# Scratch of the VectorE affine and twist moved out of the matmul banks, weights loaded in 512-wide pieces

### What is the reference?

```python
def _twist(x):
    o_r, o_i, p_r, p_i = jnp.split(x, 4, axis=-1)
    return jnp.concatenate([p_r, -p_i, -o_r, o_i], axis=-1)
...
gf = _global_net(x.mean(axis=1, keepdims=True), ...)
out = x
for _ in range(3):
    tf = _coupling_net(out, ...)   # 1024->1024->512->256 with GELU, ->1 with sigmoid
    combined = 0.7 * gf + 0.3 * tf
    coupling = 0.1 + adaptive_range * (combined - 0.5) * 2.0
    out = out + coupling * _twist(out)
...
x = x + 0.5 * _L0_ffn_ref(_layernorm(x), ...)
x = x + _L0_attn_ref(_layernorm(x), ...)      # causal linear attention with memory
x = x + 0.5 * _L0_ffn_ref(_layernorm(x), ...)
```

### What was edited?

The products of the affine and of the twist go to pAB's second bank and to two new SBUF tiles, twt0 and twt1, and no longer to pH and pG; the fourth product reuses pAB's bank after the first addition, so the order within each half is m0 m1 m2 a0 m3 a1 a2 a3. Neither operation waits for or sets the slots of pH and pG any more; the affine waits for the slot of pAB. To make room, the weights' staging buffer is 512 wide, no longer 1024, and `emit_weight_load` loads and casts pieces of at most 512 columns. `emit_weight_load` also serves other stages, where weights are at most 512 wide.

```diff
--- before.py
+++ after.py
@@ -375,33 +375,39 @@
         def emit_weight_load(blk, dram_ap, sb_tile, nkt, M, wstage, s_wld2, s_wcast,
                              use_scalar=False):
             for kt in range(nkt):
-                n = wslot_cnt.get(id(wstage), 0)
-                wslot_cnt[id(wstage)] = n + 1
-                slot = n % 2
-                sw = s_wld2[slot]
-                free_at = wslot_free.get((id(wstage), slot))
-
-                @blk.sync
-                def _(q, kt=kt, slot=slot, free_at=free_at, sw=sw):
-                    if free_at is not None:
-                        q.wait_ge(s_wcast.h, free_at)
-                    q.dma_start(out=wstage[:, slot, 0:M],
-                                in_=dram_ap[kt * 128:(kt + 1) * 128, 0:M])\
-                        .then_inc(sw.h, 16)
-                sw.v += 16
-
-                eng = GS(blk) if use_scalar else GV(blk)
-
-                @eng
-                def _(e, kt=kt, slot=slot, sw=sw, ld=sw.v):
-                    e.wait_ge(sw.h, ld)
-                    if use_scalar:
-                        i = e.copy(out=sb_tile[:, kt, 0:M], in_=wstage[:, slot, 0:M])
-                    else:
-                        i = e.tensor_copy(out=sb_tile[:, kt, 0:M], in_=wstage[:, slot, 0:M])
-                    i.then_inc(s_wcast.h, 1)
-                s_wcast.v += 1
-                wslot_free[(id(wstage), slot)] = s_wcast.v
+                for c0 in range(0, M, 512):
+                    cw = min(512, M - c0)
+                    n = wslot_cnt.get(id(wstage), 0)
+                    wslot_cnt[id(wstage)] = n + 1
+                    slot = n % 2
+                    sw = s_wld2[slot]
+                    free_at = wslot_free.get((id(wstage), slot))
+
+                    @blk.sync
+                    def _(q, kt=kt, c0=c0, cw=cw, slot=slot, free_at=free_at,
+                          sw=sw):
+                        if free_at is not None:
+                            q.wait_ge(s_wcast.h, free_at)
+                        q.dma_start(out=wstage[:, slot, 0:cw],
+                                    in_=dram_ap[kt * 128:(kt + 1) * 128,
+                                                c0:c0 + cw])\
+                            .then_inc(sw.h, 16)
+                    sw.v += 16
+
+                    eng = GS(blk) if use_scalar else GV(blk)
+
+                    @eng
+                    def _(e, kt=kt, c0=c0, cw=cw, slot=slot, sw=sw, ld=sw.v):
+                        e.wait_ge(sw.h, ld)
+                        if use_scalar:
+                            i = e.copy(out=sb_tile[:, kt, c0:c0 + cw],
+                                       in_=wstage[:, slot, 0:cw])
+                        else:
+                            i = e.tensor_copy(out=sb_tile[:, kt, c0:c0 + cw],
+                                              in_=wstage[:, slot, 0:cw])
+                        i.then_inc(s_wcast.h, 1)
+                    s_wcast.v += 1
+                    wslot_free[(id(wstage), slot)] = s_wcast.v
 
         def emit_ln(blk, x3, pC, pAB, pR, sems, want_out=None, te_pre=None):
             s_te, s_ve, s_sc = sems
@@ -905,7 +911,9 @@
                 xnp = Ep(nc.sbuf_tensor(tag + "xnp", [128, 2, DT, T], BF16))
                 x_sb2 = Ep(nc.sbuf_tensor(tag + "xsb2", [128, 2, DT, T], F32))
                 crow_bf = Ep(nc.sbuf_tensor(tag + "crow", [1, 2, T], BF16))
-                wstage = Ep(nc.sbuf_tensor(tag + "wst", [128, 2, D], F32))
+                twt0 = Ep(nc.sbuf_tensor(tag + "twt0", [128, T], F32))
+                twt1 = Ep(nc.sbuf_tensor(tag + "twt1", [128, T], F32))
+                wstage = Ep(nc.sbuf_tensor(tag + "wst", [128, 2, 512], F32))
                 if final_output:
                     outtok = Ep(nc.sbuf_tensor(tag + "otok", [128, 2, D], F32))
 
@@ -1065,27 +1073,28 @@
                         def _(v, slot=slot, b=b, ab=ab_done):
                             v.wait_ge(s_te.h, ab)
                             outf_slot[b % 2].wait(v)
-                            for ps_ in pHs + pGs:
-                                ps_.wait(v)
+                            pABs.wait(v)
                             v.tensor_copy(out=b_sb[:, :], in_=pR[:, 1, :])
+                            tq = [pAB[:, 1, :], twt0[:, :], twt1[:, :],
+                                  pAB[:, 1, :]]
                             for half in range(2):
-                                for j in range(4):
+                                def do_m(j):
                                     dt = half * 4 + j
-                                    ptmp = (pH if j < 2 else pG_)[:, j % 2, :]
-                                    v.tensor_tensor(out=ptmp, in0=xbuf(b)[:, dt, :],
+                                    v.tensor_tensor(out=tq[j],
+                                                    in0=xbuf(b)[:, dt, :],
                                                     in1=pR[:, 0, :], op=ALU.mult)
-                                for j in range(4):
+
+                                def do_a(j):
                                     dt = half * 4 + j
-                                    ptmp = (pH if j < 2 else pG_)[:, j % 2, :]
-                                    i = v.tensor_tensor(out=out_f[:, b % 2, dt, :],
-                                                        in0=ptmp, in1=b_sb[:, :],
-                                                        op=ALU.add)
+                                    return v.tensor_tensor(
+                                        out=out_f[:, b % 2, dt, :],
+                                        in0=tq[j], in1=b_sb[:, :], op=ALU.add)
+                                do_m(0); do_m(1); do_m(2); do_a(0); do_m(3)
+                                do_a(1); do_a(2); i = do_a(3)
                             i.then_inc(s_ve.h, 1)
                         s_ve.v += 1
                         aff_done = s_ve.v
                         pRs.set(s_ve)
-                        for ps_ in pHs + pGs:
-                            ps_.set(s_ve)
 
                         @blk.scalar
                         def _(s, b=b, af=aff_done):
@@ -1239,29 +1248,28 @@
                         @blk.vector
                         def _(v, b=b, cyc=cyc, cr=crep_done):
                             v.wait_ge(s_te.h, cr)
-                            for ps_ in pHs + pGs:
-                                ps_.wait(v)
                             srcq = [2, 3, 0, 1]
                             sgn = [ALU.add, ALU.subtract, ALU.subtract, ALU.add]
+                            tq = [pAB[:, 1, :], twt0[:, :], twt1[:, :],
+                                  pAB[:, 1, :]]
                             for rnd in range(2):
-                                for q_ in range(4):
+                                def do_m(q_):
                                     dts = 2 * srcq[q_] + rnd
-                                    ptmp = (pH if q_ < 2 else pG_)[:, q_ % 2, :]
-                                    v.tensor_tensor(out=ptmp,
+                                    v.tensor_tensor(out=tq[q_],
                                                     in0=xnp[:, b % 2, dts, :],
                                                     in1=pAB[:, 0, :], op=ALU.mult)
-                                for q_ in range(4):
-                                    ptmp = (pH if q_ < 2 else pG_)[:, q_ % 2, :]
-                                    i = v.tensor_tensor(
+
+                                def do_a(q_):
+                                    return v.tensor_tensor(
                                         out=out_f[:, b % 2, 2 * q_ + rnd, :],
                                         in0=out_f[:, b % 2, 2 * q_ + rnd, :],
-                                        in1=ptmp, op=sgn[q_])
+                                        in1=tq[q_], op=sgn[q_])
+                                do_m(0); do_m(1); do_m(2); do_a(0); do_m(3)
+                                do_a(1); do_a(2); i = do_a(3)
                             i.then_inc(s_ve.h, 1)
                         s_ve.v += 1
                         twist_done = s_ve.v
                         pABs.set(s_ve)
-                        for ps_ in pHs + pGs:
-                            ps_.set(s_ve)
 
                         st8[(b, "tw")] = twist_done
                         st8[(b, "rdy")] = ("ve", twist_done)
```

### What did one profiled run look like?

One profiled execution on the slowest core, in us unless ns is written; L12 is line 12 of the kernel. 1 busy time (PEld: TensorE's weight loads), 2 busy tenths in 40 slices (PEclk: granted clock), 3 DMA queues, 4 the chain that ended last, 5 costly groups with the idle time before them and its releaser, 6 DMA issues. The chain is left out here.

```text
span 5433.2 us, 34930 instructions; the slowest of 8 cores (5388.6 to 5433.2 us)
## 1 busy us (share of the span) xinstructions
PE 2680.8 (49%) x10855; PEld 1121.3 (21%) x10855; DVE 1709.1 (31%) x2383; ACT 1259.3 (23%) x1457; POOL 222.4 (4%) x203
## 2 busy tenths in 40 slices
PE   1111164554545635765765765743145546354554
PEld 0000021221212212322322322310012222122222
DVE  3222323323233231431431331425432332423323
ACT  1111132232322313013114113111123223132231
POOL 0000000000000002112012012000000000000000
PEclk7555577777777868888889888875567778677787
DMA  3433300100100022132132132132210010100000
GB/s 103 129 128 131 120 0 16 47 0 31 32 16 16 0 85 53 47 93 53 31 103 53 35 99 53 36 104 77 66 62 0 16 47 0 44 18 16 16 0 31
DMA packets 356483, 272.81 MB, mean 50 GB/s; under 512 B 271285, under 2 KB 273361, under 8 KB 356306
## 3 DMA queue, kind: packets, MB, share of 16 engines
q1 hardware_dynamic: 356306, 270.59, 16.7%
HBM read 192.96 MB, written 77.59 MB: 50 GB/s over the span
## 5 line engine op out<-in xcount | busy, mean ns | idle before, releaser
L206 PE MATMUL p1pH<-p1xnp,p1cw 128*128 128x512 bf16 x1536 | 386.2, 418 | 267.9 <-DVE p1outf L97 265.8
L206 PE MATMUL p4pH<-p4xnp,p4cw 128*128 128x512 bf16 x1536 | 388.5, 420 | 213.9 <-DVE p4outf L97 210.4
L206 PE MATMUL ptr<-idf,x0t 128*128 128x128 f32 x256 | 57.9, 397 | 444.3 <-DMA x0t<-hs 345.3
L206 PEld LDWEIGHTS p1pH<-p1xnp,p1cw 128*128 128x128 bf16 x1536 | 159.9, 106 | 499.3 <-issue 353.5
L206 PEld LDWEIGHTS p4pH<-p4xnp,p4cw 128*128 128x128 bf16 x1536 | 160.6, 106 | 447.0 <-issue 302.6
L97 DVE TENSOR_SCALAR p4crow<-row,c 1x512 bf16<-1x512 f32 x24 | 12.8, 533 | 749.5 <-ACT row L97 749.5
L97 DVE TENSOR_SCALAR p1crow<-row,c 1x512 bf16<-1x512 f32 x24 | 12.8, 533 | 743.4 <-ACT row L97 743.4
L206 PE MATMUL pA_<-xn_p,wq_strip 128*128 128x512 bf16 x512 | 137.0, 420 | 169.2 <-DVE xn_p L97 108.0
L97 ACT ACTIVATE p4h<-p4pH,b1c 128x512 bf16<-128x512 f32 x192 | 132.3, 689 | 355.0 <-PE p4pH L206 353.9
L206 PE MATMUL p1pG<-p1h,p1cw 128*128 128x512 bf16 (+1 forms) x816 | 183.8, 379 | 58.1 <-ACT p1h L97 58.1
L206 PE MATMUL p4pG<-p4h,p4cw 128*128 128x512 bf16 (+1 forms) x816 | 183.8, 379 | 57.5 <-ACT p4h L97 57.5
(11 more groups left out here) (218 smaller groups left out, 4377.5 us busy)
## 6 DMA issues: line engine op xcount, KB each, us to landing
x_sb<-x2f SPq DMA_DIRECT2D x12, 2048.0 KB, 8.9
x0t<-hs SPq DMA_DIRECT2D x8, 2048.0 KB, 10.1
x0f<-stg SPq DMA_DIRECT2D x8, 2048.0 KB, 8.0
x_sb<-x1f SPq DMA_DIRECT2D x8, 2048.0 KB, 9.6
wq_strip<-awq SPq DMA_DIRECT2D x64, 256.0 KB, 3.3
wk_strip<-awk SPq DMA_DIRECT2D x64, 256.0 KB, 3.1
wq_strip<-awm SPq DMA_DIRECT2D x64, 256.0 KB, 3.2
wo_strip<-awo SPq DMA_DIRECT2D x64, 256.0 KB, 3.6
```

Of the source, the lines that this page charges most:

```text
L206: i = getattr(e, name)(*a, **kw)
```

### How long did it take before?

| | |
|---|---|
| time, median of 3 runs | 5427.75 us (5423.89 to 5519.23) |
| profiled execution, its own time | 5434.78 us |
| its span, slowest core | 5433.2 us |
| spans of the 8 cores | 5388.6 to 5433.2 us |
| PE busy | 2680.8 us, 49% |
| DVE busy | 1709.1 us, 31% |
| ACT busy | 1259.3 us, 23% |
| p4pH matmuls: idle time of PE before them, and the part that ended with DVE p4outf | 213.9 us, 210.4 us |
| p1pH matmuls: the same with DVE p1outf | 267.9 us, 265.8 us |
| mean granted TensorE clock, slowest core | 0.751 |

### What was predicted before the run?

TensorE sets the pace in both feed-forward passes and idles for the twist between blocks' cycles. 5428 - 239 (17 handovers) + 29 (weight load) = 5218 us; predicted 5215 us, range 5170 to 5285.

### Faster or slower?

The edit saved 3.7% of the run time.

The changed kernel takes 5228.46 us (median of 10 runs) where the kernel before takes 5427.19 us: a ratio of 0.963, 95% interval 0.9619 to 0.964, or 199 us less. In the profiled execution the cores span 5187.6 to 5226.5 us, before 5388.6 to 5433.2 us.

The account below looks back on a forecast made before the run.

Parts of the forecast that it names:

- The mechanism: Feed-forward passes p1, p4: TensorE no longer stands still for the twist's scratch in pH and pG; 239 us gone.
- the gain at the handovers: First block to second, cycles 0 and 1, and p1's last cycle 2: 17 x (11.86 + 2.2) = 239 us gone.
- the cost of the weight load: cw1 in 16 pieces, not 8: 16 x 2.2 - 8 x 2.6 = 14 us a pass, 29 us in both.
- the rival: Against the main cause: scratch in SBUF and new order shorten VectorE's own work; time stays near 5228 us; no chance given.
- the other 29: Handovers back to the first block, to the next pair or with statistics between: 0, give or take 30 us in all.
- the slow restart: TensorE's first matmuls after standing still: 2.2 us, saved at 17 handovers, perhaps paid twice at handovers back.
- The affine: Handovers behind the second block's affine: ScalarE's 3.61 us cast waits for it ahead of the first GELU; gain about nothing.

### Why was the prediction right?

The forecast was 5215 us (its sum gives 5218), range 5170 to 5285, and the measured time is 5228.5 us. The mechanism was right. That the number came so close is in part luck: the gain at the handovers was put 28 us too high and the cost of the weight load 11 to 13 us too high, and the two errors work against each other.

**The main cause.** Right, and shown. The kernel became faster because TensorE no longer waits, between two blocks' cycles, for the twist on VectorE, which had its scratch in the four banks that the next block's matmuls need. With the new scratch and order kept and only the waits for those banks put back, the kernel took 5425 to 5435 us again, and the cycles of the two passes (from each pass's first coupling row to its last) together took 2574.8 us against 2375.9 us: 199 us are that wait. That VectorE's work had become shorter was the rival, and this run rules it out as the main cause. The Trainium skill (Perfetto Trace Analysis, Matmuls) says that independent matmul groups should rotate through different PSUM banks so that the evacuation of one overlaps the next group's matmuls. This kernel does rotate, over the two banks each of pH and pG. The runs add what the twist's scratch in those same banks cost it, 199 us.

**Which handovers gain.** Right: of the 46 handovers from one block's cycle to the next, the 17 from the first block of a pair to the second with nothing between were forecast to gain, and they gained 211 us; the other 29 gained 2 us in all where nothing, give or take 30, was forecast. The count comes from asking, at each handover, what else stands between the twist and the next first-layer matmul.

**Why the others gained nothing.** Right. At the handover back to the first block, ScalarE stands in program order at the second block's cast, which waits for the twist; TensorE filled two banks early and then waited 7.26 us. The forecast had also said that the slow restart may be paid twice here, and it was: over ten such handovers the first matmul came 9.3 us earlier, but the new wait took 7.2 us and the 64 matmuls took 19.3 us, not 16.4. With that cast moved behind the first block's next cycle, eight such handovers fell from 29.1 to 29.7 us to 19.2 to 19.7 us, and the kernel took 5143 us. The same move in the kernel before changed nothing (ratio 0.9996). The Trainium skill (PSUM — Partial Sum Buffer, Engine vs sequencer instructions) states that ScalarE's queue is strictly first in, first out. The trace agrees: the first GELU's input was complete about 9 us before it ran, behind a cast that first waited for the twist and then took 3.60 us.

**The affine.** That freeing its banks would be worth nothing was right: with its waits alone put back the kernel took 5221.8 to 5226.3 us (0.9627 of before), though 151 us of TensorE's waits for the affine returned in the list of waits.

**The size of one hidden handover.** Too large: 14.06 us each (11.86 us of idle time and 2.2 us for a slow restart), 239 us together; measured 12.43 us each, 211 us together. The idle time went as forecast, and 2.2 us was a good estimate of the restart before: 64 first-layer matmuls took 16.23 us on average there, 2.1 us over the 14.1 us at full clock. The step that failed is that the slow restart would go with the idle time. It does not: with no idle time before them, the 64 matmuls still take 15.77 us on average. Only 0.5 us of the 2.2 was saved; the other 1.7 us, 17 times, are 29 us, about the 28 us by which the term was too large. Even the 0.5 us are mostly not due to the freed banks: with the new scratch and order and the waits put back, the same matmuls took 15.88 us behind a wait of 11.8 us.

**The weight load.** Too large as well: 14 us a pass forecast, 29 us in both; with 512-wide pieces alone put into the kernel before, the passes started 8.2 and 7.5 us later, 15.7 us together. The step that failed is the price per piece, read from one core's few pieces: 2.6 us for a wide one and 2.2 us for a 512-wide one, where the mean over eight cores and both passes is 2.5 us before and, for the 16 pieces of the changed kernel, 1.8 us. By these the load grows by 16 x 1.8 - 8 x 2.5 = 9 us a pass; from the first issue to the last cast it grew by 8.7 and 6.6 us. The Trainium skill (SBUF — State Buffer, The DMA setup-cost knee) fits a transfer by about 2 us plus its bytes over 436 GB/s. Worked out from that page's fit, an estimate is 2.6 us for 256 KB and 3.2 us for 512 KB and, with two in flight, (16 x 2.6 - 8 x 3.2) / 2 = 8 us a pass. This case agrees with the 8 us but not with the two durations, which measured 3.0 and 4.4 us from issue to landing on the core looked at, so the agreement is in part chance.

**What was not in the sum.** The new order of the twist and the affine, with half of the scratch in SBUF, is worth 16.5 us over both passes (cycles of 2591.3 us before, 2574.8 us with the waits put back). Each operation is as long as before. 9.4 us of it lie at the 17 handovers, and so within the 211 us above: with the waits put back the first matmul started 12.18 us after the coupling row's, not 12.37, and the 64 matmuls took 15.88 us, not 16.23. Why these matmuls met a better clock was not tested. The term pays for the longer start, and no more. In the cycles, 199 + 16.5 = 215.5 us, and less the longer start of 17.8 us that is 198 us, against 199 us measured.

### What carries over to other kernels?

Scratch of one engine in the banks that another engine's next work needs can turn an off-path operation into a serial one, as it did here; count its worth by going through the handovers one by one, and ask at each what stands next in the program order of every engine involved. A wait in the list that vanishes is only a gain if no second one, here a cast ahead of the GELUs, ends at the same time; 151 us of waits came back here at no cost. When a first hold is removed, look at once for the next: moving one cast was worth nothing before the change and 84 us after it. And an idle time that goes need not take the slow matmuls behind it along: price the two apart.

### What did the runs show of the hardware?

In the changed kernel the granted clock of TensorE is low behind a light stretch without any long stop. Stretches of one hidden handover after the change, core 1 (us, busy time and count of PE, PEld, DVE, ACT and POOL, then the granted clock, DMA share, GB/s):

```profile
3922.20:3936.00 13.80, 9.98 (x44) 4.06 (x45) 0.53 (x1) 4.80 (x7) 0.00 (x0) 1.00 0.00 0
3936.00:3941.00 5.00, 5.00 (x16) 1.90 (x15) 4.63 (x8) 0.69 (x1) 0.00 (x0) 0.66 0.00 0
3941.00:3946.00 5.00, 5.00 (x25) 2.27 (x24) 4.70 (x8) 2.06 (x3) 0.00 (x0) 1.00 0.01 3
```

At the end of a cycle TensorE does layers 3 and 4 and the coupling row, small groups with gaps of 1.1 to 1.6 us. Right behind them, with TensorE busy without a break, the clock is 0.66 on average, a mix of the 1.2 GHz and the 2.4 GHz level, and 16 matmuls take 5 us; then it is 1.00 and 25 matmuls fit in 5 us.

At the handovers back to the first block the change makes TensorE pay this twice (same columns, core 1):

```profile
4067.00:4073.40 6.40, 6.29 (x16) 2.10 (x16) 5.60 (x10) 0.00 (x0) 0.00 (x0) 0.57 0.00 1
4080.60:4086.00 5.40, 5.39 (x13) 1.88 (x14) 0.00 (x0) 1.32 (x2) 0.00 (x0) 0.50 0.01 3
4086.00:4093.80 7.80, 7.80 (x36) 3.36 (x34) 0.00 (x0) 2.75 (x4) 0.00 (x0) 0.99 0.00 0
```

The 16 early matmuls run at a mean of 0.57, and after the wait of 7.26 us the next ones run at 0.50, the low level, again. At the ten handovers of this kind the first-layer matmuls take 28.5 us more in all than before (192.5 us against 164.0), which is most of how TensorE's busy time grew by 38 us with the same matmuls. It is also why these handovers ended 7.1 us later in all although their matmuls began sooner.

VectorE's use of pAB's second bank beside matmuls into pH showed no cost: its operations have means of 0.68 to 0.70 us, in the kernel before, where TensorE stands idle beside the twist at 27 of the 46 handovers, as in the one after, where at 17 of these it works beside the whole twist.
